# Moving a layer norm's normalization from the pumped convolution stage to the head of the matmul stage

## The edit

The statistics stay in the pumped generator up to the two sum matmuls; mean, variance, broadcast and normalization move to the head of the tile that uses them. The projection is taken from the unnormalized `r1x`: the mean is corrected by one matmul of `caneg` (negated column sums of `catb`, computed once in the setup) with the mean row, and the scale is applied to the gate logits and to the gates. The 64 normalize operations run on VectorE one chunk at a time, each chunk followed by TensorE's matmul of the first group for that chunk. The bias is loaded once, in the setup.

```diff
+        sy.waits("T", [tk_cat, tk_ocb, sy.tok("S"), sy.tok("V")])
+        for it in range(NCH):
+            camm = T.matmul(ps[2][0:1, 0:36], onescb[:, :], catb[:, it * 36:(it + 1) * 36],
+                            start=(it == 0), stop=(it == NCH - 1))
+        t_ca = sy.inc("T", camm)
+        sy.waits("V", [t_ca])
+        t_caneg = vch(V.tensor_scalar_mul, caneg[0:1, :], ps[2][0:1, 0:36], -1.0)
...
             t_s2 = sy.inc("T", T.matmul(ps[3][0:1, 0:512], onesc[:, :], accQ[:, :], start=True, stop=True))
-            yield
...
-            for blk in range(4):
-                yield
-                sy.waits("V", [t_sigB])
-                for it in range(blk * 8, blk * 8 + 8):
-                    cs = slice(it * TT, (it + 1) * TT)
-                    vch(V.tensor_sub, nrmt[:, :], rb[:, cs], mB[:, :])
-                    vch(V.tensor_mul, rb[:, cs], nrmt[:, :], sigB[:, :])
...
-            sy.waits("T", [bank_r.get(6), tk_cat, x1tok])
+            sy.waits("V", [t_s1, t_s2, bank_w.get(("outf", 0))])
+            t_mr = vch(V.tensor_scalar_mul, m_row[0:1, :], ps[4][0:1, 0:512], 1.0 / D4)
...
+            t_sig = sch(S.activation, sigrow, lnt2, AF.Exp, scale=-0.5)
+            sy.waits("T", [bank_r.get(6), tk_cat])
             for it in range(NCH):
...
+            t_pj = sy.inc("T", T.matmul(ps[6][0:36, 0:512], caneg[0:1, :], m_row[0:1, :],
+                                        start=False, stop=True))
+            sy.waits("T", [bank_r.get(0), bank_r.get(1), sy.tok("V"), t_sig])
+            m1 = sy.inc("T", T.matmul(ps[0][0:128, 0:512], onesr[0:1, :], m_row[0:1, :], start=True, stop=True))
+            m2 = sy.inc("T", T.matmul(ps[1][0:128, 0:512], onesr[0:1, :], sigrow, start=True, stop=True))
...
+            t_gv = vch(V.tensor_mul, geexp, ps[6][32:36, 0:512], sigB[0:4, :])
+            sy.waits("S", [t_gv])
+            t_ge = sch(S.activation, geexp, geexp, AF.Exp)
...
             t_b4 = sy.inc("T", T.matmul(ps[7][0:4, 0:512], onesr[0:1, 0:4], ginv2, start=True, stop=True))
+            sy.waits("V", [t_sigB, t_s1, t_s2, t_convS])
+            sy.waits("T", [tk_cat, bank_r.get(5), bank_w.get(("wdma", 0))])
+            for it in range(NCH):
+                cs = slice(it * TT, (it + 1) * TT)
+                vch(V.tensor_sub, nt[:, :], rb[:, cs], mB[:, :])
+                tnq = vch(V.tensor_mul, rb[:, cs], nt[:, :], sigB[:, :])
+                sy.waits("T", [tnq])
+                T.matmul(ps[5][0:128, 0:512], rb[:, it * TT: it * TT + 128],
+                         wtb[0][:, it * 512:(it + 1) * 512], start=(it == 0), stop=False)
...
             t_g4 = vch(V.tensor_mul, gates4, geexp, ps[7][0:4, 0:512])
+            t_g4s = vch(V.tensor_mul, gates4, gates4, sigB[0:4, :])
...
-                        if 1 <= gidx <= 22:
+                        if 1 <= gidx <= 17:
                             conv_pump()
```

More of the change, by code:

```diff
@@ L136, in build_nc @@
         tc = sb("tc", [64, 2], F32)
+        biasrb2 = sb("biasrb2", [1, D4], BF16)
         onesrb = sb("onesrb", [1, 128], BF16)
@@ L162, in build_nc @@
         gdma("GS", onescb[:, :], onescd.ap())
+        tk_bb = gdma("GS", biasrb2[0:1, :], biasd.ap())
         gdma("GS", onesrb[0:1, :], onesrd.ap())
-        t_bB = sy.tok("GS")
+        t_bB = tk_bb
         tk_setup = sy.tok("GS")
@@ L685, in build_nc @@
         bmt2 = sb("bmt2", [32, 1024], BF16)
-        biasb2 = sb("biasb2", [1, 1024], BF16)
         eyeb = sb("eyeb", [128, 128], BF16)
@@ L697, in build_nc @@
         nt = sb("nt", [128, 512], BF16)
-        nrmt = sb("nrmt", [128, 512], BF16)
         ntf = sb("ntf", [128, 512], F32)
         projf = ntf[0:32, 0:TT]
+        caneg = sb("caneg", [1, 36], F32)
         m_row = outf[0][0:1, 0:TT]
@@ L719, in build_nc @@
         bank_r = {}
+        sy.waits("T", [tk_cat, tk_ocb, sy.tok("S"), sy.tok("V")])
[5 more added lines that the diff above has]
+        t_caneg = vch(V.tensor_scalar_mul, caneg[0:1, :], ps[2][0:1, 0:36], -1.0)
+        bank_r[2] = t_caneg
         t_ssm = t_ssm + [t_bf]
@@ L727, in build_nc @@
         bmt_war = {}
-        conv_state = [None] * 8
+        conv_state = [None, None, None, None, None, None, None]
         def conv_gen(t, war):
@@ L787, in conv_gen @@
             t_s2 = sy.inc("T", T.matmul(ps[3][0:1, 0:512], onesc[:, :], accQ[:, :], start=True, stop=True))
-            bank_r["accT"] = sy.tok("T")
-            yield
[L790 to L811, removed]
-            for blk in range(4):
-                yield
-                sy.waits("V", [t_sigB])
-                for it in range(blk * 8, blk * 8 + 8):
-                    cs = slice(it * TT, (it + 1) * TT)
-                    vch(V.tensor_sub, nrmt[:, :], rb[:, cs], mB[:, :])
-                    vch(V.tensor_mul, rb[:, cs], nrmt[:, :], sigB[:, :])
+            conv_state[2] = t_s1
+            conv_state[3] = t_s2
             conv_state[4] = sy.tok("V")
@@ L821, in conv_gen @@
             conv_state[6] = sy.tok("S")
-            conv_state[7] = sy.tok("V")
+            bank_r["accT"] = sy.tok("T")
         def conv_pump():
@@ L883, in bmt_dma @@
             sy.waits("G", [bmt_war.get(os % 2)] + t_postsetup)
[L884 to L887, removed]
+            bmt_tok[os % 8] = gdma(f"GB{os % 2}", bmt2[:, (os % 2) * 512:(os % 2 + 1) * 512],
+                                   AP(BmTd.ap().tensor, (os % 8) * 512, [[D4, 32], [1, 512]]))
         for t in range(ntile):
@@ L898, in build_nc @@
             rb = r1x[t % 2]
+            t_s1 = conv_state[2]
+            t_s2 = conv_state[3]
             t_conv = conv_state[4]
@@ L901, in build_nc @@
             t_convS = conv_state[6]
-            x1tok = conv_state[7]
             sy.waits("V", [t_convS, t_convT])
@@ L909, in build_nc @@
                 uq_tok[1] = u_dma(t + 1, 1, [t_conv, t_convT, t_convS])
-            sy.waits("T", [bank_r.get(6), tk_cat, x1tok])
-            for it in range(NCH):
-                mm = T.matmul(ps[6][0:36, 0:512], catb[:, it * 36:(it + 1) * 36],
-                              rb[:, it * TT:(it + 1) * TT], start=(it == 0), stop=(it == NCH - 1))
-            t_pj = sy.inc("T", mm)
+            sy.waits("V", [t_s1, t_s2, bank_w.get(("outf", 0))])
+            t_mr = vch(V.tensor_scalar_mul, m_row[0:1, :], ps[4][0:1, 0:512], 1.0 / D4)
@@ new lines, in build_nc @@
+            vch(V.tensor_mul, lnt2, m_row[0:1, :], m_row[0:1, :])
+            e_st = vch(V.scalar_tensor_tensor, lnt2, ps[3][0:1, 0:512], 1.0 / D4, lnt2,
+                       OP.mult, OP.subtract)
+            bank_r[4] = e_st
+            bank_r[3] = e_st
+            bank_r["psC"] = e_st
+            t_var = vch(V.tensor_scalar_add, lnt2, lnt2, EPS)
+            sy.wait("S", t_var)
+            sch(S.activation, lnt2, lnt2, AF.Ln)
+            t_sig = sch(S.activation, sigrow, lnt2, AF.Exp, scale=-0.5)
@@ new lines, in build_nc @@
+            sy.waits("T", [bank_r.get(6), tk_cat])
+            for it in range(NCH):
+                T.matmul(ps[6][0:36, 0:512], catb[:, it * 36:(it + 1) * 36],
+                         rb[:, it * TT:(it + 1) * TT], start=(it == 0), stop=False)
+            sy.waits("T", [t_mr])
+            t_pj = sy.inc("T", T.matmul(ps[6][0:36, 0:512], caneg[0:1, :], m_row[0:1, :],
+                                        start=False, stop=True))
+            sy.waits("T", [bank_r.get(0), bank_r.get(1), sy.tok("V"), t_sig])
@@ L916, in build_nc @@
+            m1 = sy.inc("T", T.matmul(ps[0][0:128, 0:512], onesr[0:1, :], m_row[0:1, :], start=True, stop=True))
+            m2 = sy.inc("T", T.matmul(ps[1][0:128, 0:512], onesr[0:1, :], sigrow, start=True, stop=True))
+            bank_w[0], bank_w[1] = m1, m2
+            sy.waits("S", [m1, m2])
+            sch(S.copy, mB[:, :], ps[0][0:128, 0:512])
+            t_sigB = sch(S.copy, sigB[:, :], ps[1][0:128, 0:512])
+            bank_r[0] = t_sigB
+            bank_r[1] = t_sigB
             sy.wait("V", t_pj)
@@ L917, in build_nc @@
             e_pj = vch(V.tensor_copy, projf, ps[6][0:32, 0:512])
-            sy.waits("S", [t_pj, bank_w.get(("outf", 1))])
-            t_ge = sch(S.activation, geexp, ps[6][32:36, 0:512], AF.Exp)
-            bank_r[6] = t_ge
+            sy.waits("V", [t_sigB, bank_w.get(("outf", 1))])
+            t_gv = vch(V.tensor_mul, geexp, ps[6][32:36, 0:512], sigB[0:4, :])
+            bank_r[6] = t_gv
+            sy.waits("S", [t_gv])
+            t_ge = sch(S.activation, geexp, geexp, AF.Exp)
             sy.waits("T", [t_ge, tk_oc, bank_r.get(7)])
@@ L930, in build_nc @@
             bank_w[7] = t_b4
+            sy.waits("V", [t_sigB, t_s1, t_s2, t_convS])
[7 more added lines that the diff above has]
+                         wtb[0][:, it * 512:(it + 1) * 512], start=(it == 0), stop=False)
+            t_x1 = sy.tok("V")
             sy.waits("V", [t_b4, t_ge])
             t_g4 = vch(V.tensor_mul, gates4, geexp, ps[7][0:4, 0:512])
-            bank_r[7] = t_g4
-            sy.waits("T", [bank_r[7], t_g4, tk_e4])
```

(12 more changed lines are left out.)

## The program it belongs to

```python
x = u                                            # (2, 8192, 4096)
x = layernorm(x + s4(x), axis=-1)                # s4: causal long convolution along the 4096 axis, + D*x
base  = x @ W.T + b                              # 4096 x 4096
gates = softmax(x @ Wr.T)                        # 4 experts
proj  = x @ A.T                                  # 4 experts, rank 8
lora  = sum_e 2 * gates[e] * (proj[e] @ Bm[e].T)
x = layernorm(x + base + lora, axis=-1)
```

## Baseline

| | |
|---|---|
| median of 2 runs | 1846.8 us (1838.83 to 1854.77) |
| profiled execution | 1843.53 us |
| its span on the slowest core | 1842.5 us |
| spans of the 8 cores | 1821.3 to 1842.5 us |
| mean granted TensorE clock | 0.889 to 0.898 of full speed |
| PE busy | 1287.9 us (70%) |
| DVE busy | 602.3 us (33%) |
| ACT busy | 266.0 us (14%) |
| chain that ended last, by engine | PE 57%, DMA 21%, DVE 12% |

### Its profile

How to read it: one execution, slowest core, us unless ns; L and a number is a source line. 1 busy time by engine, 2 the same in 40 slices (tenths; PEclk the granted TensorE clock), 3 DMA queues, 4 the chain that set the end, 5 groups by cost and what they waited for, 6 DMA issues and landing times.

```text
span 1842.5 us, 16304 instructions; the slowest of 8 cores (1821.3 to 1842.5 us)
## 1 busy us (share of the span) xinstructions
PE 1287.9 (70%) x5620; PEld 551.9 (30%) x5620; DVE 602.3 (33%) x1244; ACT 266.0 (14%) x450; POOL 90.1 (5%) x145
## 2 busy tenths in 40 slices
PE   0143554301698685679599989969998995999980
PEld 0012441100243231233234434323443432344430
DVE  2343115216223333242354453134445413211113
ACT  0020005400032220000133300012331000000000
POOL 3000001000000000100000000000000000000000
PEclk9999999755799896889799989979998997999995
DMA  4000003991259994897434423553542244343304
GB/s 84 14 5 9 3 1 32 125 206 57 46 73 187 195 197 127 144 228 224 174 119 136 170 92 115 197 178 117 138 163 104 93 184 166 121 173 115 162 0 182
DMA packets 84633, 223.70 MB, mean 121 GB/s; under 512 B 13349, under 2 KB 63621, under 8 KB 80198
## 3 DMA queue, kind: packets, MB, share of 16 engines
q0 software_dynamic: 61024, 154.91, 34.5%
q1 hardware_dynamic: 23526, 67.74, 10.1%
HBM read 206.94 MB, written 67.43 MB: 149 GB/s over the span
## 4 chain that ended last, share of the span: by engine, by line
PE 57%; DMA 21%; DVE 12%; issue 4%; ACT 2%; another core or an unknown queue 2%; POOL 1%; DVEq 1%; SPq 0%; ACTq 0%; POOLq 0%
PE ps L953 41%; DMA wtb<-WT 10%; DMA o<-outf 8%; DVE outf L105 2%; PE ps L957 2%; PE ps L913 2%; PE ps L960 1%; DVE r1x L105 1%; DVE nrmt L105 1%; DVE accS L105 1%; PE ps L280 1%; DMA scr<-col 1%; PE ps L745 1%; DVEq L53 1%
## 5 line engine op out<-in xcount | busy, mean ns | idle before, releaser
L953 PE MATMUL ps<-wtb,r1x 128*128 128x512 bf16 x4096 | 939.9, 389 | 116.2 <-DVE scr L105 116.2
L953 PEld LDWEIGHTS ps<-wtb,r1x 128*128 128x128 bf16 x4096 | 401.8, 100 | 652.6 <-issue 208.9
L105 DVE BATCH_NORM_STATS2 bnb<-scr 128x6 f32<-128x512 bf16 x128 | 88.8, 694 | 193.6 <-ACT scr L110 181.4
L105 DVE TENSOR_TENSOR accS<-accS,r1x 128x512 f32<-128x512 f32 x128 | 88.6, 692 | 174.2 <-ACT r1x L110 163.4
L110 ACT CAST scr<-ps 128x512 bf16<-128x512 f32 x64 | 37.5, 586 | 572.8 <-PE ps L960 535.6
L105 DVE TENSOR_SCALAR outf<-scr,bnagg,sigcol 128x512 f32<-128x512 bf16 x128 | 69.9, 546 | 119.2 <-DMA o<-outf 115.3
L105 DVE CAST scr<-ps 128x512 bf16<-128x512 f32 x64 | 44.2, 691 | 164.6 <-PE ps L960 158.2
L105 DVE TENSOR_TENSOR accQ<-accQ,uTb 128x512 f32<-128x512 f32 x128 | 88.7, 693 | 18.0 <-DVE accS L105 10.9
L110 ACT CAST carry<-ps 128x512 bf16<-128x512 f32 x64 | 37.5, 586 | 394.3 <-PE ps L747 392.2
L110 ACT ACTIVATE uTb<-r1x 128x512 bf16<-128x512 bf16 x128 | 80.7, 630 | 12.3 <-ACT r1x L110 0.7
L110 ACT CAST r1x<-ps 128x512 bf16<-128x512 f32 x128 | 75.0, 586 | 35.4 <-PE ps L756 28.0
(11 more groups left out here) (534 smaller groups left out, 723.1 us busy)
## 6 DMA issues: line engine op xcount, KB each, us to landing
wtb<-wscr POOLq DMA_DIRECT2D x24, 4096.0 KB, 13.0
wtb<-WT POOLq DMA_DIRECT2D x8, 4096.0 KB, 36.8
wscr<-wtb SPq DMA_DIRECT2D x8, 4096.0 KB, 14.4
o<-outf SPq DMA_DIRECT2D x128, 256.0 KB, 2.1
uTb<-uT POOLq DMA_DIRECT2D x16, 1024.0 KB, 11.9
g<-cvb_re POOLq DMA_DIRECT2D x1, 1024.0 KB, 7.5
g<-cvb_im POOLq DMA_DIRECT2D x1, 1024.0 KB, 11.0
bmt<-BmTd POOLq DMA_DIRECT2D x32, 32.0 KB, 12.1
```

Source lines behind the costliest of these rows:

```text
L105: t = sy.inc("V", fn(*a, **kw))
L953: T.matmul(ps[bi][0:128, 0:512], rb[:, it * TT + tb * 128: it * TT + (tb + 1) * 128], wtb[par][:, it * 512:(it + 1) * 512], start=(it == 0 ...
```

## Measured

New time over old: 1.0265, so slower.

| | before | after |
|---|---|---|
| median | 1856.02 us (10 runs) | 1893.12 us (11 runs) |
| lowest | 1837.84 us | 1889.86 us |
| profiled execution | 1843.53 us | 1889.78 us |
| span of the slowest core in it | 1842.5 us | 1888.8 us |
| mean granted TensorE clock, 8 cores | 0.889 to 0.898 | 0.877 to 0.882 |

The ratio after to before is 1.0265, 95% interval 1.0209 to 1.032: the change makes the kernel slower. The medians include executions in which one die ran longer at a lower granted clock; the ratio leaves them out.

The account below looks back on a forecast made before the run. TensorE bounds the weight product; at boundaries, the gates and VectorE's normalize-and-store sweep do. Boundaries 108, less stall 27 and early first group 11, plus setup 4, net 74 us slower: 1919 us, 8 times in 10 between 1880 and 1945.

Parts of the forecast that it names:

- 36 us for each of three boundaries: Tile boundaries: normalize operations ahead of VectorE's store sweep add 36 us at each of three, 108 us in all.
- The prediction's step: Boundary, end of projection to first of 32 output chunks: about 8 us before, about 44 us after the change.
- its price of 1 us for a broadcast: Boundary, TensorE: mean correction and two broadcasts new on the path, about 1 us each, by the pair of 2.04 us.
- The stall given back: Weight product, tiles 0 to 2: TensorE's stall for the statistics goes, some 9 us each, 27 us in all.
- The claim beside it: Pumped stage: VectorE has time to spare and TensorE doesn't wait for the 64 normalize operations there.
- the early first group: Tile 0: first group starts under the normalize operations, finishing about 11 us earlier; the weight loads behind move with it.
- the setup's column sums: Setup: computing the new column sums adds about 4 us.
- The other side: Boundaries cost 20 us each through overlap, tile 0 gains all 35 us: about 1849 us, no slower; within 2% 0.09.

## Looking back

### Why the prediction was right in its direction and range, and too high by 25 us

**The main cause: 64 VectorE operations moved onto the boundary's serial chain.** A boundary runs here from the last eviction of one tile to the first eviction of the next. In it VectorE does its part of the gates, then normalizes and stores the 32 chunks of the tile before, and only then evicts the new tile's first group; TensorE has three PSUM banks and stops when they are full. What is put ahead of the stores on VectorE lengthens the boundary by nearly its full time. The boundaries grew from 62 to 97 us (means), 104.3 us in all three. Two runs show it from both sides. With 64 equal but useless operations put there in the kernel before (34.1 us), nothing else moved, each boundary grew by 32.5 to 33.0 us, although TensorE worked beside them for 27.80 of 35 us. With the 64 normalize operations (the sweep) left out of the changed kernel in tiles 1 to 3, the boundaries fell from 97 to 75 us and the kernel took 1825.26 us, less than the 1893.12 us with them. The forecast was 36 us for each of three boundaries, 108; measured 104.3.

**What a boundary's growth is made of.** The prediction's step, about 8 us from the end of the projection to the first output chunk before and about 44 after, held within a microsecond: counted from the start of the projection, which takes 7.1 us in both, it was 15.2 us before and 51.4 us after, 36.2 more. The mean correction and the broadcasts took 0.97, 1.09 and 1.14 us on TensorE, the two copies 0.59 us each, the sweep 34.1 us. The terms that the prediction names come to 41 us of its 44; the expansion of the gates (1.89 us) and the scaled projection (0.69 us), which stay behind the sweep, it does not name. And its price of 1 us for a broadcast came out by luck. It was half of a row of 2.04 us, read as the pair; that row (line 804) is one broadcast alone, and the other (line 805) took 1.71 us. Both ran at a granted clock of 0.50, the lower level, after TensorE had waited 4.6 us; at the boundary they stand right behind the projection, and the granted clock is 0.90 in the mean. With the sweep left out, the same stretch took 29 us, 14 more than before: the new small steps, and TensorE's first group (9.02 us), which stands ahead of the gates' expansion in its order. So leaving the sweep out of the changed kernel gave back 21.6 us per boundary and not 34.

**The stall given back.** In the kernel before, TensorE waited inside the product with W for the next tile's statistics, which it had to broadcast. The prediction said that taking the broadcasts out of there gives some 9 us per tile; it gave 10.2 (20.3 in tiles 1 and 2). The kernel before shows the wait, in the waits of TensorE from 930 to 1182:

```profile
PE ps L804 <- DVE bnb L105: 4.6, 1, 4.6
```

With the two broadcasts (2.04 and 1.71 us, where the prediction counted 2 us for both) and the group behind them (9.23 us in place of 7.01) this makes 10.6 us. The kernel after has no such wait. The claim beside it, that the pumped operations themselves (the normalizing, done in parts between the groups of the product) cost nothing because VectorE has time to spare there, held too: with them alone left out of the kernel before, the weight stages stayed at 259.8 us; with the reciprocal root and the broadcasts left out as well, they fell to 249.8 and 249.6 us.

**What was mis-sized: tile 0.** The prediction had 11 us for the early first group, 9 for the stall, and 4 lost in the setup, 16 us net. It was 34.6 us, and this makes 18.6 of the 25 us between 74 forecast and 48.9 measured. First, the early start. Before, the sweep, the projection, the gates and the first group stood one behind the other; after, the projection starts right behind the sums of the statistics, and the gates and the first group run under the sweep. From the end of the sums to the end of the first group it took 71.1 us before and 52.1 after (means of 8 cores), 19.0 less. The prediction's 11 us leave room for the first group, 9.46 us before, but not for the gates' 8 us, which go under the sweep too. The third load of W, which leaves when the first column block is done, went out 17.4 us earlier (mean of 8 cores); with the new order in tile 0 alone it was 16.9 us, and there tile 0 ended 21.9 us earlier on the six cores whose loads were not late. The projection was also faster: the chain of waits has its 32 matmuls in tile 0 at 7.45 us in the kernel after (granted clock 0.93 from 429 to 437),

```profile
427.50 1.71 PE ps L796 x2
429.21 7.45 PE ps L904 x32
...
480.90 0.58 PE ps L976
```

and at 10.04 us in the kernel before (0.70 from 472 to 482), where TensorE had stood idle for 35 us at a granted clock of 0.50, the lower of its two levels (1.2 of 2.4 GHz):

```profile
426.19 1.72 PE ps L787 x2
...
471.94 10.04 PE ps L913 x32
...
499.88 0.22 PE ps L960
```

In each, the first row is the second of the two sum matmuls, and the last the end of the first group.

Second, no run shows the 4 us for the setup's column sums: the sums of tile 0 ended at 423.9 us before and at 423.8 after (means). Third, the stall. GpSimd's timeline, the sixth and seventh load of W, first in the kernel before (core 3), then after (core 0):

```profile
666.09 1.73 POOL L119 DMA_DIRECT2D wtb<-WT  x1 [34.57 <-PE ps L756]
...
739.59 1.73 POOL L119 DMA_DIRECT2D wtb<-WT  x1 [70.79 <-PE ps L960]
```

```profile
646.44 1.71 POOL L119 DMA_DIRECT2D wtb<-WT  x1 [35.05 <-PE ps L765]
...
708.75 1.71 POOL L119 DMA_DIRECT2D wtb<-WT  x1 [60.08 <-PE ps L976]
```

The step is 73.5 us before and 62.3 after on these cores, 75.8 and 62.4 in the means, so 13.4 us came back here. Of these, 10.8 lie behind the two sum matmuls, where the broadcasts stood: from there to the seventh load it was 30.6 us before, 19.9 after, and 19.8 with pumped operations, root and broadcasts left out of the kernel before. The wait itself is the same 4.6 us as in the other tiles. The other 2.6 us lie ahead of the sums, where VectorE waits for the sixth load to land. The 21.9 us of the early start and the 10.8 us of the stall make 32.7 of the 34.6 us; the other 2 us are not explained by a run.

**The range.** 1880 to 1945 us held the 1893.12 us. The other side was a boundary that costs only 20 us, with all 35 us of the sweep gained in tile 0 besides the stall. Neither came: the boundaries cost 35 us each, and of tile 0's 34.6 us the early start gave 17 to 22.

### What to carry to other kernels

Work that costs nothing while its engine has time to spare is not free where the same engine holds up a stage, here by the eviction that frees a PSUM bank. Before moving it, ask what stands behind it in the order of that engine. The Trainium skill says in "Perfetto Trace Analysis", section "Optimization Strategy", that a kernel's most-contended engine can change from regime to regime and that interleaving the regimes can help; this trace agrees, since the change took an interleaving apart and each of three boundaries grew by about 35 us. What was worth having of the change lies in tile 0, where the operations stood alone anyway, and in the two broadcasts that no longer stall TensorE inside the product with W; no run here had both and the sweep still in the pumped stage.

### What the runs showed of the hardware

**The speed of the sweep.** One normalize operation on 128 x 512 bf16 elements took 425 ns in either place, and the next one on the same engine started 0.53 us after it: 64 of them took 34.1 us with 27.2 us busy. The Trainium skill, in "VectorE: DVE Perf Modes", section "The perf-mode tier table (the rule you actually need)", has a `tensor_tensor` on bf16 capped at twice the base rate. The busy time here agrees with an estimate from that page's 1224 ns for 2048 elements and 2293 ns at the base rate: they give 0.52 ns per element at the doubled rate, and so about 422 ns for 512.

**Loads that a pair of cores gets late.** In two kernels one pair of neighbouring cores had its loads of W in tile 0 landing late: a median of 42.8 us on core 2 against 33.6 us on core 0 in the kernel with the new order in tile 0 alone. Tile 0 then ended 31 to 40 us later on that pair than on the mean of the other six, at nearly the same granted clock (0.888 and 0.892 against 0.894 to 0.901 as means over the span), and as the metric is the slowest of eight cores, it covered a gain of 22 us. The pair was cores 2 and 3 in that kernel, and cores 6 and 7 in the one without the pumped operations. Why it falls on a pair, and when, no run here shows.

**A lower granted clock in an unchanged stage.** In the kernel with the useless sweep, in tile 3's weight stage, the stretches of core 0 and core 3 (us, then busy and count of PE, PEld, DVE, ACT and POOL, granted clock, DMA share, GB/s) were

```profile
1672.00:1925.00 253.00, 250.21 (x966) 98.48 (x983) 30.72 (x45) 8.79 (x15) 9.28 (x18) 0.85 0.26 101
```

```profile
1672.00:1880.00 208.00, 208.00 (x939) 86.88 (x936) 27.73 (x40) 8.20 (x14) 7.69 (x15) 1.00 0.30 120
```

TensorE was busy in both (250.21 of 253 us and all of 208), the granted clock was 0.85 and 1.00, and the stage took 256 and 223 us. Both cores had done the same work before it, so what brought core 0's clock down is open; it is the reason why that run's boundaries are compared here and not its time.
